# Layer-1 attention with weights normalised first, split into high and low parts, and multiplied feature-major

**Trace summary.** How to read it: one execution, slowest core, us unless ns; L and a number is a source line. 1 busy time by engine, 2 the same in 40 slices (tenths; PEclk the granted TensorE clock), 3 DMA queues, 4 the chain that set the end, 5 groups by cost and what they waited for, 6 DMA issues and landing times.

```text
span 895.5 us, 17816 instructions
## 1 busy us (share of the span) xinstructions
PE 804.9 (90%) x5656; PEld 685.8 (77%) x5656; DVE 627.4 (70%) x1213; ACT 483.3 (54%) x944; POOL 337.2 (38%) x367
## 2 busy tenths in 40 slices
PE   2917888988789999999896999999999999989898
PEld 2615666666657899896684999999999999989787
DVE  5497999999759878865796655565656555645663
ACT  4437888888436566635367554454544445432350
POOL 4154565656243444223492332223233222230320
PEclk9968999999999999999998999999999999999999
DMA  3005000000059000000002000000000000000001
GB/s 129 1 0 235 1 1 0 0 0 1 1 158 229 1 0 0 0 2 0 1 1 106 1 2 0 0 0 0 0 0 0 0 0 0 1 1 1 0 1 48
DMA packets 5415, 20.69 MB, mean 23 GB/s; under 512 B 832, under 2 KB 3648, under 8 KB 4672
## 3 DMA queue, kind: packets, MB, share of 16 engines
q1 hardware_dynamic: 5376, 20.18, 7.0%
HBM read 19.13 MB, written 1.05 MB: 23 GB/s over the span
## 4 chain that ended last, share of the span: by engine, by line
PE 68%; DVE 17%; issue 7%; ACT 4%; POOL 1%; DVEq 1%; DMA 0%; SPq 0%; ACTq 0%; POOLq 0%
PE PS L829 14%; PE PS L147 8%; PE PS L148 7%; PE PS L149 7%; PE PS L818 7%; PE PS L802 5%; PE PS L807 5%; PE PS L803 4%; DVE AL L356 3%; DVE OT L404 2%; PE PS L546 2%; DVE STK L383 1%; PE PS L728 1%; PE PS L806 1%; PE PS L940 1%
## 5 line engine op out<-in xcount | busy, mean ns | idle before, releaser
L902 DVE TENSOR_REDUCE NM<-PS 128x128 f32 (+10 forms) x128 | 96.9, 758 | 89.1 <-PE PS L807 87.5
L829 PE MATMUL PS<-KV,PT 128*128 128x64 f32 x1152 | 142.9, 269 | 0.3 <-DVE QT L909 0.3
L829 PEld LDWEIGHTS PS<-KV,PT 128*128 128x128 f32 x1152 | 138.7, 192 | 0.5 <-DVE QT L909 0.5
L889 ACT ACTIVATE PB<-PS,NM 128x1024 f32<-128x1024 f32 (+1 forms) x64 | 61.1, 955 | 103.7 <-DVE NM L902 103.6
L333 ACT ACTIVATE AT<-PS 128x512 f32<-128x512 f32 x160 | 95.7, 624 | 27.2 <-PE PS L259 27.2
L877 POOL TENSOR_TENSOR QL<-QT,QH 128x1024 fp32r<-128x1024 f32 x15 | 35.4, 2362 | 158.6 <-ACT QH L867 158.6
L802 PE MATMUL PS<-KH,QH 128*128 128x384 f32 (+1 forms) x192 | 75.9, 395 | 7.5 <-DVE KL L1475 6.5
L840 DVE COPY PT<-PS 128x512 f32<-128x512 f32 (+3 forms) x128 | 74.6, 583 | 4.2 <-PE PS L818 3.7
L807 PE MATMUL PS<-KH,QL 128*128 128x384 f32 (+1 forms) x192 | 76.2, 397 | 0.0
L332 ACT ACTIVATE AH<-PS 128x512 fp32r<-128x512 f32 x112 | 69.7, 622 | 9.6 <-PE PS L259 9.3
L803 PE MATMUL PS<-KL,QH 128*128 128x384 f32 (+1 forms) x192 | 67.0, 349 | 0.0
(11 more groups left out here) (286 smaller groups left out, 2185.8 us busy)
## 6 DMA issues: line engine op xcount, KB each, us to landing
WO<-in_wo SPq DMA_DIRECT2D x1, 3072.0 KB, 28.1
UP<-in_up SPq DMA_DIRECT2D x1, 2560.0 KB, 9.2
DOWN<-in_down SPq DMA_DIRECT2D x1, 2560.0 KB, 15.0
WQN<-in_wqn SPq DMA_DIRECT2D x1, 1536.0 KB, 6.8
WV<-in_wv SPq DMA_DIRECT2D x1, 1536.0 KB, 15.1
GU<-in_gu SPq DMA_DIRECT2D x1, 1536.0 KB, 6.8
X<-in_x SPq DMA_DIRECT2D x2, 512.0 KB, 3.9
WRN<-in_wqr SPq DMA_DIRECT2D x1, 1024.0 KB, 29.7
```

Of the source, the lines that this page charges most:

```text
L829: last = nc.tensor.matmul(PS[:, O_BANK, 0:KVR], PT[:, n % 4, tile(sb % 4)], KV[:, sb, :], start=(sb == 0), stop=(sb == tt))
L889: nc.scalar.activation(p_view(i), s_view(i), ACT.Exp, bias=NM[:, col], accum_out=LS[:, col])\
L902: nc.vector.tensor_reduce(NM[:, bass.ds(8 * h + ORDER[i], 1)], s_view(i), axis=AX.X, op=ALU.max, negate=True)\
```

**Timings so far.**

| what | value |
|---|---|
| time, median of 3 runs | 897.76 us (897.62 to 900.29) |
| the profiled execution's own time | 897.22 us |
| its span | 895.5 us, mean granted TensorE clock 0.977 |
| busy over the span: TensorE, VectorE, ScalarE, GpSimd | 90%, 70%, 54%, 38% |
| value products (line 829), busy | 142.9 us in 1,152 records |
| transposes of weights (line 818) from the large buffer, busy | 56.3 us in 416 records |
| ScalarE copy of a 128x512 turned group, 600 to 700 us | 575 ns |
| VectorE copy of a 128x512 turned group, 600 to 700 us | 684 ns |
| VectorE subtraction, PSUM less SBUF, 128x512 (line 969) | 0.69 us |

**Computes.**

```python
def _L1_attn_ref(x, wq_down, wq_nope, wq_rope, wkv_down, wv_up, wk_nope, wk_rope, wo):
    ...                                  # q_latent = x @ wq_down; kv_latent = x @ wkv_down (64 wide); rope on 64 features
    q = jnp.concatenate([q_c, q_r], axis=-1)
    k = jnp.concatenate([k_c, k_r], axis=-1)
    scores = jnp.einsum('bthd,bshd->bhts', q, k) * scale
    scores = jnp.where(causal[None, None], scores, jnp.finfo(scores.dtype).min)
    probs = jax.nn.softmax(scores, axis=-1)
    out = jnp.einsum('bhts,bshd->bthd', probs, v).reshape(b, t, H * D)   # v = kv_latent @ wv_up
    return out @ wo
```

**Modification.** The exponentials of a unit are multiplied by the reciprocal of their row sum on GpSimd, in place, before they are turned. Blocks are then transposed in FP32 as before, but grouped by pairs of query tiles: a group has two key tiles for two query tiles, ten groups a head in place of twelve. ScalarE copies each group out of PSUM as its high part (fp32r) and VectorE subtracts to give the low part. The value product has the stationary operand [V high | V low] (128 columns) and the turned weights as moving operand, 256 query columns wide, once with the high and once with the low part. The result has features on partitions: 64 rows of the product with V high and 64 with V low, which ScalarE copies out in two halves and GpSimd adds into QT. The query tiles run in the order 7, 1, 6, 0, 5, 3, 4, 2. The high part of the next head's keys goes from ScalarE to GpSimd. The transposes ahead of the output projection are dropped, its split reads QT directly in one piece per tile, the split of W2 runs on GpSimd during the last head, and the loads of the FFN weights wait for the last value product.

```diff
@@ -115,9 +115,11 @@
                                      ("QTOK", [P, 2, H1 * DR], F32), ("KTOK", [P, 2, H1 * DR], F32))
         TQ, TK = place(8, ("TQ", [P, 2, H1 * DR], F32), ("TK", [P, 2, H1 * DR], F32))
 
-        PB, PT, NM, LS, RL, PBS = place(
-            8, ("PB", [P, 2, T], F32), ("PT", [P, 4, 512], F32), ("NM", [P, H1 * NT], F32),
-            ("LS", [P, H1 * NT], F32), ("RL", [P, H1 * NT], F32), ("PBS", [P, 2, T // 2], F32))
+        PB, PBS = place(8, ("PB", [P, 4, T], F32), ("PBS", [P, 4, T // 2], F32))
+        PTH, PTL, KVS, NM, LS, RL = place(
+            117, ("PTH", [P, 4, 512], F32R), ("PTL", [P, 4, 512], F32R), ("KVS", [P, NT, 3 * KVR], F32R),
+            ("NM", [P, 2 * NT], F32), ("LS", [P, 2 * NT], F32), ("RL", [P, 2 * NT], F32))
+        OC = RT[:].rearrange("p a b -> p (a b)")
         QH, QL, KH, KL = place(143, ("QH", [P, 2, T], F32R), ("QL", [P, 2, T], F32R),
                                ("KH", [P, 2, T], F32R), ("KL", [P, 2, T], F32R))
         OTH, OTL = place(143, ("OTH", [P, 2, H1 // 2, P], F32R), ("OTL", [P, 2, H1 // 2, P], F32R))
...
-                eng.wait_ge(sem("a_pd"), 8 * h + done)
+        ORDER = (7, 1, 6, 0, 5, 3, 4, 2)
+        S_SMALL, PT_BANKS, O_BANK = 4, (5, 6), 7
+
+
+
+        PAIRS = (3, 0, 2, 1)
+        PAIR_OF = (0, 0, 0, 0, 1, 2, 2, 2, 3, 3)
+        BANK_OF = (0, 1, 2, 3, 0, 0, 1, 2, 0, 1)
+        GROUPS = 10
...
+        TURNED = ((4,), (5,), (6,), (7, 8), (9,), (0,), (1,), (2, 3))
+        SUMMED = ((1,), (2, 3), (4,), (5,), (6,), (7,), (8, 9), (0,))
+        COPIED = {2: 0, 3: 1, 6: 2, 7: 3}
+
...
@@ -786,15 +784,19 @@
 
         def p_view(i):
 
-            keys = (ORDER[i] + 1) * P
-            return (PBS if i % 2 else PB)[:, i // 2 % 2, 0:keys]
+            return (PBS if i % 2 else PB)[:, i // 2, 0:(ORDER[i] + 1) * P]
+
+        def stat(buf, p, i):
+            c = p * NT + ORDER[i]
+            return buf[:, c:c + 1]
...
+        def group_parts(n):
+
+            j, b = PAIRS[PAIR_OF[n]], BANK_OF[n]
+            parts = [(k, t) for k in (2 * b, 2 * b + 1) for t in (2 * j, 2 * j + 1) if k <= t]
+            return [(k, t, i * P) for i, (k, t) in enumerate(parts)]
+
+        def group_width(n):
+            return len(group_parts(n)) * P
+
+        def a_transpose(pe, h, n):
+
+            pe.wait_ge(sem("a_pn"), 8 * h + READY[PAIR_OF[n]])
+            past(pe, "a_pl", GROUPS * h + n - 1)
+            for k, t, c in group_parts(n):
+                last = nc.tensor.transpose(PS[:, PT_BANKS[n % 2], c:c + P], p_view(ORDER.index(t))[:, tile(k)], IDF[:, :])
+            last.then_inc(sem("a_t"), 1)
+
+        def a_values(pe, h, p, n):
+
+            pair = PAIR_OF[n]
+            j, b = PAIRS[pair], BANK_OF[n]
+            pe.wait_ge(sem("a_pl"), GROUPS * h + n + 1)
+            if b == 0:
+                past(pe, "a_oc", 8 * h + 2 * pair)
+            slot = (GROUPS * p + n) % 4
+            for k in (2 * b, 2 * b + 1):
+                final = k == 2 * j + 1
+                c, skip = 256 * (k % 2), P if final else 0
+                o = PS[:, O_BANK, skip:256]
+                v = KVS[:, k, p * KVR:p * KVR + 2 * KVR]
+                nc.tensor.matmul(o, v, PTH[:, slot, c:c + 256 - skip], start=(k == 0), stop=False)
+                last = nc.tensor.matmul(o, v, PTL[:, slot, c:c + 256 - skip], start=False, stop=final)
+            last.then_inc(sem("a_pv"), 1)
+
+        def pe_back(pe, h, p, i):
+
+            for n in TURNED[i]:
+                if i >= 5 and not (isinstance(h, int) and h == H1):
+                    a_transpose(pe, h, n)
+                if i < 5 and not (isinstance(h, int) and h == 0):
+                    a_transpose(pe, h - 1, n)
+            for n in SUMMED[i]:
+                if i == 7 and not (isinstance(h, int) and h == H1):
+                    a_values(pe, h, p, n)
+                if i < 7 and not (isinstance(h, int) and h == 0):
+                    a_values(pe, h - 1, 1 - p, n)
 
...
-        def a_hi(act, h, p, what):
+        def a_query_hi(act, h, p):
+            past(act, "a_s", 8 * (h - 1))
+            nc.scalar.copy(QH[:, p, :], QT[:, bass.ds(h, 1), :].rearrange("p o t -> p (o t)"))\
+                .then_inc(sem("a_qh"), 1)
+
+        def a_key_hi(pool, h, p):
+            r = ring_rows(p)
             if not (isinstance(h, int) and h < 2):
-                act.wait_ge(sem("a_s"), 8 * (h - 1))
-            if what == 0:
-                nc.scalar.copy(QH[:, p, :], QT[:, bass.ds(h, 1), :].rearrange("p o t -> p (o t)"))\
-                    .then_inc(sem("a_hi"), 1)
+                pool_wait(pool, "a_s", 8 * (h - 1))
+            pool_wait(pool, "a_pn", 8 * (h - 1) + 3)
+            nc.gpsimd.tensor_copy(KH[r, p, :], key_rows(h, p)).then_inc(sem("a_kh"), 1)
+            pool_wait(pool, "a_kh", h + 1)
+
+        def a_query_lo(pool, h, p, half):
+            cols = slice(512 * half, 512 * half + 512)
+            pool_wait(pool, "a_qh", h + 1)
+            last = nc.gpsimd.tensor_tensor(QL[:, p, cols], QT[:, bass.ds(h, 1), cols].rearrange("p o t -> p (o t)"),
+                                           f(QH[:, p, cols]), ALU.subtract)
+            if half:
+                last.then_inc(sem("a_qlo"), 1)
+
+        def a_key_lo(pool, h, p, half):
+            r, cols = ring_rows(p), slice(512 * half, 512 * half + 512)
+            pool_wait(pool, "a_pn", 8 * (h - 1) + 5 + half)
+            nc.gpsimd.tensor_tensor(KL[r, p, cols], key_rows(h, p)[:, cols], f(KH[r, p, cols]), ALU.subtract)                .then_inc(sem("a_klo"), 1)
+            pool_wait(pool, "a_klo", 2 * h + half + 1)
+
...
+        def a_exp(act, h, p, i):
+            act.wait_ge(sem("a_m"), 8 * h + i + 1)
+            past(act, "a_t", GROUPS * (h - 1) + DONE[pair_at(i)])
+            nc.scalar.activation(p_view(i), s_view(i), ACT.Exp, bias=stat(NM, p, i), accum_out=stat(LS, p, i))\
+                .then_inc(sem("a_p"), 1)
+
+        def a_turned_hi(act, h, p, n):
+            act.wait_ge(sem("a_t"), GROUPS * h + n + 1)
+            past(act, "a_pv", GROUPS * h + n - 3)
+            w = group_width(n)
+            nc.scalar.copy(PTH[:, (GROUPS * p + n) % 4, 0:w], PS[:, PT_BANKS[n % 2], 0:w]).then_inc(sem("a_ph"), 1)
+
+        def a_out(act, h, p, pair):
+
+            act.wait_ge(sem("a_pv"), GROUPS * h + DONE[pair])
+            past(act, "a_on", 2 * (h - 1) + 1 + pair // 2)
+            j = PAIRS[pair]
+            cols, o = slice(256 * j, 256 * j + 256), PS[:, O_BANK, 0:256]
+            nc.scalar.copy(QT[ring_rows(p), bass.ds(h - p, 1), cols].rearrange("p o t -> p (o t)"), o[ring_rows(p)])\
+                .then_inc(sem("a_oc"), 1)
+            nc.scalar.copy(OC[ring_rows(p), cols], o[ring_rows(1 - p)]).then_inc(sem("a_oc"), 1)
+
...
+        def a_max(dve, h, p, i):
+            dve.wait_ge(sem("a_s"), 8 * h + i + 1)
+            nc.vector.tensor_reduce(stat(NM, p, i), s_view(i), axis=AX.X, op=ALU.max, negate=True).then_inc(sem("a_m"), 1)
+
+        def a_weight(dve, h, p, i):
+
+            dve.wait_ge(sem("a_p"), 8 * h + i + 1)
+            nc.vector.reciprocal(stat(RL, p, i), stat(LS, p, i)).then_inc(sem("a_rl"), 1)
+
+        def a_turned_lo(dve, h, p, n):
+            dve.wait_ge(sem("a_ph"), GROUPS * h + n + 1)
+            slot, w = (GROUPS * p + n) % 4, group_width(n)
+            nc.vector.tensor_tensor(PTL[:, slot, 0:w], PS[:, PT_BANKS[n % 2], 0:w], f(PTH[:, slot, 0:w]), ALU.subtract)\
+                .then_inc(sem("a_pl"), 1)
...
+        def a_normalise(pool, h, p, i):
+            pool_wait(pool, "a_rl", 8 * h + i + 1)
+            nc.gpsimd.tensor_scalar(p_view(i), p_view(i), stat(RL, p, i), None, ALU.mult).then_inc(sem("a_pn"), 1)
+
+        def a_out_sum(pool, h, p, part, turns):
+
+            pool_wait(pool, "a_oc", 8 * h + 4 + 4 * part)
+            pool_wait(pool, "a_pn", turns)
+            rows = ring_rows(p)
+            o = QT[rows, bass.ds(h - p, 1), :].rearrange("p o (j t) -> p (o j) t", j=4)
+            c = OC[rows, :].rearrange("p (j t) -> p j t", j=4)
+            js = slice(1, 3) if part else slice(0, 4, 3)
+            nc.gpsimd.tensor_tensor(o[:, js, :], o[:, js, :], c[:, js, :], ALU.add).then_inc(sem("a_on"), 1)
+            pool_wait(pool, "a_on", 2 * h + part + 1)
+
...
+        def pool_step(pool, h, p, i, final=False):
+            later = isinstance(h, int) and h == H1
+            early = isinstance(h, int) and h == 0
+            if i and not later:
+                a_normalise(pool, h, p, i - 1)
+            if i == 0 and not early:
+                a_normalise(pool, h - 1, 1 - p, NT - 1)
+            if not (later or final):
+                if i in (1, 2):
+                    a_query_lo(pool, h + 1, 1 - p, i - 1)
+                if i == 3:
+                    a_key_hi(pool, h + 1, 1 - p)
+                if i in (5, 6):
+                    a_key_lo(pool, h + 1, 1 - p, i - 5)
+            if i in (4, 7) and not early:
```

(258 more changed lines are left out.)

**Outcome.** New time over old: 1.119, so slower.

The changed kernel takes 1,006.24 us (median of 4 runs, 1,004.99 to 1,006.86) against 898.50 us for the kernel before (4 runs): a ratio of 1.119, with a 95% interval of 1.117 to 1.121. It is slower by 12%, where the forecast was 848 us.

The account below looks back on a forecast made before the run. TensorE bounds the attention loop; with four engines near 15 us, a head falls from 19.45 to 16.7 us. Gains of 44 us there and 7 us at the projection, less 1 us, sum to 50 us: 848 us, range 831 to 874.

Parts of the forecast that it names:

- the price of 4,608 scaled columns: GpSimd's scaling of the weights in the attention loop: 4.3 us plus eight starts a head, GpSimd near 14.5 us.
- The rival: GpSimd scales weights at 2.36 us per 1,024 columns: 10.6 us, GpSimd 20 us a head, 905 us; slower had chance 0.05.
- TensorE's saving: Attention loop: value products fall from 8.5 to 4.8 us a head, TensorE's work by 3.7 us to about 15.7 us.
- the old products: FP32 value products in the attention loop: 72 passes a head at 1.90/16 = 0.119 us, 8.5 us.
- The estimates for ScalarE and VectorE: Attention loop: each at 14 us a head, each turned group costing a 0.58 us copy and a 0.69 us subtraction.
- the projection's: Output projection behind the loop: 64 transposes go, about 0.9 us for each of eight tiles, 7 us together.

**Why the prediction was wrong.**

The forecast was 848 us and a gain of 50 us; the kernel takes 1,006 us, 108 us more than before.

**The main cause is the scaling of the weights on GpSimd: 13.8 us a head.** It brings GpSimd to 22.5 us of work and, with 3.8 us of gaps, to a head of 26.26 us, where the kernel before needed 19.45 us with TensorE as the bound. With that multiplication alone left out, the kernel took 879.2 us, 127 us less, and a head 18.49 us. With it moved to VectorE, and nothing left out, it took 887.3 us, and a head 18.7 us.

**The step that failed is the price of 4,608 scaled columns.** The forecast took the pace of GpSimd's cast, 1.89 us for 2,048 columns, and got 4.3 us plus starts a head. The cast is a copy; the scaling is a multiplication. Between 128 and 1,024 columns the multiplication grew from 0.604 to 2.845 us, 2.50 ns a column, about three times the 0.83 ns between the casts of 512 (0.622 us) and 2,048 columns. With one constant as the factor 1,024 columns still took 2.77 us, so the operand read for each partition is not the reason; why this operation is dearer even than one with two operands stays open. The casts, in the groups of GpSimd before:

```profile
L983 POOL CAST GUH<-GU 128x512 fp32r<-128x512 f32 x5 | 3.1, 622 | 12.9 <-PE PS L149 12.9
```

On that price the Trainium skill (GPSIMD Engine Reference, section 4.1) calls operations of one input on GpSimd "roughly line-rate". The cast, at 0.83 ns a column, agrees with it and this multiplication, at 2.50 ns, does not; the measurement decides.

**The rival had the right mechanism and a price still too low.** It scaled at the two-operand rate, 2.36 us for 1,024 columns, and came to 10.6 us a head, 20 us of GpSimd and 905 us. The measured terms are 13.8 us and 22.5 us, and on top came 3.8 us of gaps a head, in about 2.5 us of which GpSimd waited for its own operation before. Slower was given a chance of 0.05, although the long arithmetic rows of GpSimd in the trace stood at the slow pace, and one of them was the old division by the row sums, itself a multiplication by reciprocals:

```profile
L929 POOL TENSOR_TENSOR QT<-QT,RL 128x512 f32<-128x512 f32 x2 | 2.1, 1042 | 23.3 <-DVE QT L909 14.5 <-DVE RL L923 8.9
```

It took 1.04 us for 512 columns, where the cast took 0.62. At its pace 4,608 columns cost 9.4 us. So the rows before spoke for the rival, and none of 512 columns or more showed a price as high as the measured one.

**TensorE's saving was real but smaller than said.** The value products did become shorter. The forecast had TensorE at 15.7 us a head and a head of 16.7 us with waits. With the scaling left out, TensorE was busy for 92.1% of 18.49 us, 17.0 us, and for the other 1.5 us a head mostly waited for ScalarE to empty the single output bank. So even without GpSimd's bound the loop would have given 0.96 us a head, 15 us in all, not 44. Whether that wait would fall away with a second output bank was not tried: all eight banks are in use. The forecast had priced the old products too high: it divided the 1.90 us that 16 passes are recorded with by 16, and the last record of such a run reaches into the next product, which started 1.71 us after the first pass (649.64 us):

```profile
651.35 0.42 PE L802 MATMUL PS<-KH,QH 128*128 128x384 f32 x1
```

Counted from each start to the next, the products held TensorE for about 7.4 us a head before (560 to 760 us), not 8.5, and with the scaling left out the new ones for 5.2 us (560 to 726 us), not 4.8: a saving of 2.2 us and not 3.7.

**The estimates for ScalarE and VectorE were near, the projection's was high.** By the share of a head in the kernel after, ScalarE has 15.1 us (forecast 14) and VectorE 12.6 us (forecast 14). The transposes ahead of the output projection went, and four of the seven distances between tiles fell from 3.74 to 2.88 us, the 0.9 us forecast; the last stayed at 3.31 us, and the stretch from the first addition behind the projection to the end shrank by 4.9 us, not 7.

**The order of GpSimd's work and the length of the chain are not the cause.** With the next head's keys computed first the time was 1,012.2 us, and TensorE waited up to 5.0 us a head for the query parts instead of 5.4 us for the key parts. With the scaling left out the chain still went through every other stage, and a head fell by 7.8 us; with the scaling on VectorE it went through all of them, and a head took 18.7 us.

**What to carry to other kernels.**

Price an operation on GpSimd by a row of the same kind of operation; here the cast said nothing of the multiplication, and where only both bounds are to be had, the dear one belongs in the sum as soon as the engine's total then exceeds the period it has to fit in. When a change frees the bounding engine by loading a slower one, add up the new engine's whole work and its gaps between dependent operations before anything is credited to the first. And a wait that names one tile ("the low key parts") may only name the last item of a full queue: reordering the queue then renames the wait.

**What the runs showed of the hardware.**

The same scaling on VectorE depends on what GpSimd does meanwhile. Timeline of VectorE in the kernel that has the scaling there (887.3 us):

```profile
600.90 0.76 DVE L939 TENSOR_SCALAR PB<-PB,RL 128x1024 f32<-128x1024 f32 x1
...
614.59 1.47 DVE L939 TENSOR_SCALAR PB<-PB,RL 128x640 f32<-128x640 f32 x1
```

and GpSimd in the same stretch:

```profile
601.88 2.50 POOL L883 TENSOR_TENSOR QL<-QT,QH 128x512 fp32r<-128x512 f32 x2 [5.07 <-ACT QH L869]
...
614.43 1.28 POOL L975 TENSOR_TENSOR QT<-QT,RT 64x512 f32 x1 [3.98 <-ACT RT L913]
```

With GpSimd idle, 1,024 columns took 0.76 us; 640 columns that began 0.16 us into a GpSimd sum took 1.47 us and ended 0.35 us after it, twice the time for fewer columns. It was so throughout: the groups of VectorE by shape, 600 to 700 us, have 640 columns at 1.44 us and 768 columns at 0.62 us.

```profile
L939 DVE TENSOR_SCALAR PB<-PB,RL 128x640 f32<-128x640 f32 x5 | 7.2, 1436 | 0.2
...
L939 DVE TENSOR_SCALAR PB<-PB,RL 128x768 f32<-128x768 f32 x5 | 3.1, 621 | 0.2
```

The Trainium skill (SBUF — State Buffer, section "Who interferes with whom") says that these two engines share one port pair under an exclusive lock; the rows agree with it. Nothing points to such contention as the reason of the slow multiplication on GpSimd: in the kernel after the 16 operations of 1,024 columns never took more than 2.857 us, against a mean of 2.845 us.

The mean granted clock was 0.90 between 700 and 800 us in the kernel after and 1.00 between 600 and 700 us with the scaling left out (the two levels are 1.2 and 2.4 GHz). The first score product behind TensorE's 5.4 us wait, at 720.19 us, took 0.79 us, where others of its shape took 0.40 us. The granted clock between 720.2 and 723.4 us was 0.50, the lower level, after TensorE had stood for those 5.4 us. TensorE's busy time rose to 19.0 us a head (699.49 to 725.75 us), from 17.0 us with the scaling left out. The head did not wait for TensorE's work as a whole, but these slow first scores come ahead of the reciprocal of VectorE that GpSimd waits 1.0 us a head for.
